# Combine weights of nine units spread by DMA instead of TensorE, group mask on GpSimd, part stores ahead of the even key masks

## The diff under test

Units 23 to 31 no longer take their weights from pC. TensorE writes all combine rows once (two matmuls at unit 12), ScalarE copies them to O, a DMA stores them to DRAM, and for each of the nine units two DMAs spread one row each over 64 partitions into a ring of three slots, CW; VectorE multiplies from there. HID has 13 slots instead of 16. The three steps of the group mask move from VectorE to GpSimd, between the third and the fourth clearing of the value tiles. All part stores are issued ahead of the even key masks; these now copy runs of four heads out of odd masks that are already filled (4,096 bytes at a time and partition, before 512). Some steps move by a unit: the values of block 0, the parts of block 1, the split of weight chunks 2 and 3, the load of chunk 2.

```diff
     UPC = CHUNK * NBLK
-    HID_SLOTS = 16
+    HID_SLOTS = 13
+    SPREAD_SLOTS = 3
+    FIRST_SPREAD = 23
     HH_SLOTS = 4
     ATT_AT = {19: 0, 33: 1}
-    PARTS_AT = 7
+    PARTS_AT = 8
     COMBINE_AT = 6
-    HIGH_AT = {0: 1, 4: 2, 9: 3, 13: 4, 17: 5, 21: 6, 25: 7, 28: 8}
+    HIGH_AT = {0: 1, 5: 2, 10: 3, 13: 4, 17: 5, 21: 6, 25: 7, 28: 8}
     FIRST_WEIGHTED = 10
...
-    V_AT = {5: (0, 0), 6: (0, 1), 20: (1, 0), 21: (1, 1)}
-    ROWS_AT = {10: [("c", 0)], 17: [("m", 0)], 31: [("m", 1)]}
+    V_AT = {6: (0, 0), 7: (0, 1), 20: (1, 0), 21: (1, 1)}
+    ROWS_AT = {10: [("c", 0)], 12: [("w", 0)], 17: [("m", 0)], 31: [("m", 1)]}
     MAX_FROM = {9: 0, 22: 1}
-    MAX_STEP = 2
+    MAX_STEPS = ((2, 2, 2, 2, 2, 2, 1), (2, 2, 2, 2, 2, 2, 1))
     QB = 32
     MAX_FILLS = -(-NT * H // MAX_HEADS)
-    MAX_AT = {n + i: (b, MAX_STEP * i, min(MAX_STEP * (i + 1), MAX_FILLS))
-              for n, b in MAX_FROM.items() for i in range(-(-MAX_FILLS // MAX_STEP))}
+    MAX_AT = {n + i: (b, sum(MAX_STEPS[b][:i]), sum(MAX_STEPS[b][:i + 1]))
+              for n, b in MAX_FROM.items() for i in range(len(MAX_STEPS[b]))}
+    assert all(sum(steps) == MAX_FILLS for steps in MAX_STEPS)
     beside = {n: [] for n in range(UNITS)}
...
         HID = sb("HID", [P, HID_SLOTS, TB])
+        CW = sb("CW", [P, SPREAD_SLOTS, TB])
         HH = sb("HH", [P, HH_SLOTS, TB], f32r)
...
                     n = len(range(rows.start, rows.stop, rows.step or 1))
-                    sp.dma_start(KS[rows, 0, h0:h1, :, :].rearrange("p h s r -> p (h s) r"),
-                                 maskb[rows, :].rearrange("p (a r) -> p a r", a=1)
-                                 .broadcast_to([n, (h1 - h0) * SEQ, L])).then_inc(s_kmd, 16)
+                    sp.dma_start(KS[rows, 0, h0:h1, :, :].rearrange("p (a h) s r -> p a (h s r)", h=RUN_HEADS),
+                                 KS[rows, 1, 0:RUN_HEADS, :, :].rearrange("p (a h) s r -> p a (h s r)", a=1)
+                                 .broadcast_to([n, (h1 - h0) // RUN_HEADS, RUN_HEADS * SEQ * L])).then_inc(s_kmd, 16)
             def load_stacks(b, s):
...
                 if b == 0:
+                    sp.wait_ge(s_kid, 16 * len(sum(K_ROWS, ())))
                     sp.dma_start(KS[STACK, 0, :, s, 0:WIN], stacked(ki_dram)).then_inc(s_kis[s], 16)
...
                                  MT[a * H:(a + 1) * H, :]).then_inc(s_mr, 16)
+            def spread(n):
+                j, b = divmod(n, NBLK)
+                k = n - FIRST_SPREAD
+                if k >= SPREAD_SLOTS:
+                    sp.wait_ge(s_hid, n - SPREAD_SLOTS + 1)
+                for i in range(2):
+                    e = 2 * j + i
+                    sp.dma_start(CW[i * I:(i + 1) * I, k % SPREAD_SLOTS, :],
+                                 cw_dram[b, e:e + 1, :].broadcast_to([I, TB])).then_inc(s_cwl[k % SPREAD_SLOTS], 16)
             def store(b):
...
             sp.dma_start(bias[:, :], gate_bias.rearrange("(a e) -> a e", a=1).broadcast_to([P, E])).then_inc(s_bias, 16)
-            sp.wait_ge(s_mask, 6)
-            fill_even_masks(0, H // 2)
-            fill_even_masks(H // 2, H)
             load_weights(1)
-            store_parts(0, 0)
+            store_parts(0, *range(NPART))
             sp.wait_ge(s_ki, 4)
                 store_rows(ki_dram, kip, a, K_ROWS[a], s_kid)
-            store_parts(0, 1, 2)
+            sp.wait_ge(s_kfirst, 1)
+            fill_even_masks(0, H // 2)
+            fill_even_masks(H // 2, H)
             sp.wait_ge(s_qfill, 2)
             sp.wait_ge(s_pst[0], 16 * NPST)
-            sp.wait_ge(s_kid, 16 * len(sum(K_ROWS, ())))
             for s in range(SEQ):
...
                 sp.dma_start(XR[:, b, :], x_t[b]).then_inc(s_xr, 16)
+            sp.wait_ge(*used("w", 0))
+            sp.dma_start(cw_dram.rearrange("b e t -> (b e) t"), O[0:NBLK * E, :]).then_inc(s_cws, 16)
             max_rows(0)
                 load_stacks(1, s)
+            sp.wait_ge(s_cws, 16)
+            for n in range(FIRST_SPREAD, FIRST_SPREAD + SPREAD_SLOTS + 2):
+                spread(n)
             max_rows(1)
+            for n in range(FIRST_SPREAD + SPREAD_SLOTS + 2, SH * NBLK):
+                spread(n)
             for b in range(NBLK):
...
                     pool.tensor_tensor(pairs[:, :, i], four[:, :, x], four[:, :, y], ALU.add).then_inc(s_rg, 1)
+            def route_group_mask():
+                pool.wait_ge(s_rt, 1)
+                pool.tensor_scalar(GR[:, :, 0:NGRP], GR[:, :, 0:NGRP], TAKEN, None, ALU.is_equal).then_inc(s_rm, 1)
+                pool.wait_ge(s_rm, 1)
+                pool.tensor_tensor(MS[:, :, :].rearrange("p t (g a) -> p t g a", g=NGRP),
+                                   SB_[:, :, :].rearrange("p t (g a) -> p t g a", g=NGRP),
+                                   GR[:, :, 0:NGRP].rearrange("p t (g a) -> p t g a", a=1)
+                                   .broadcast_to([P, NTA, NGRP, E // NGRP]), ALU.mult).then_inc(s_rm, 1)
+                pool.wait_ge(s_rm, 2)
+                pool.tensor_scalar(flat(MS), flat(MS), 0.0, None, ALU.add).then_inc(s_rm, 1)
             def selection():
...
             key_init_parts()
-            def values_cleared():
-                for u in range(SEQ * NQ):
+            def clear_values(u0, u1):
+                for u in range(u0, u1):
                     pool.memset(V[:, u, :], 0.0).then_inc(s_vz, 1)
+            def values_ones():
                 pool.wait_ge(s_vz, SEQ * NQ)
                 if n == 0:
-                    values_cleared()
+                    clear_values(0, 3)
+                    route_group_mask()
+                    clear_values(3, SEQ * NQ)
+                    values_ones()
                 if n == COMBINE_AT:
...
                 last.then_inc(s_fr, 1)
+            def combine_sums(b):
+                dst = fill("w", b)
+                pe.wait_ge(s_sel, 3)
+                pe.wait_ge(*used("c", 0))
+                for a in range(NBLK):
+                    last = nc.tensor.matmul(dst[a * E:(a + 1) * E, :], SEL[:, 0:E * I:I],
+                                            CTP[:, a * TB:(a + 1) * TB], start=True, stop=True)
+                last.then_inc(s_fr, 1)
             def combine_broadcast(n):
                 j, b = divmod(n, NBLK)
-                if j == SH:
+                if j == SH or n >= FIRST_SPREAD:
                     return
...
                         combine_rows(use[1])
+                    elif use[0] == "w":
+                        combine_sums(use[1])
                 casts = list(weighted_at[n])
...
                                                 .rearrange("p (g i d) -> p i g d", g=NG, i=HG), copy)
-                last.then_inc(used("v", b, s)[0], 1)
+                if half == 1:
+                    last.then_inc(used("v", b, s)[0], 1)
             def max_rows(b):
                                      copy).then_inc(used("c", b)[0], 1)
+            def combine_sums(b):
+                act.wait_ge(*ready("w", b))
+                nc.scalar.activation(O[0:NBLK * E, :], front("w", b)[0:NBLK * E, :],
+                                     copy).then_inc(used("w", b)[0], 1)
             def fill_queries(h0, h1):
...
                                      .broadcast_to([P, (h1 - h0) * NT * 2, WIN]), copy).then_inc(s_qfill, 1)
-            def fill_odd_masks(s, h0, h1):
+            def fill_first_masks():
                 act.wait_ge(s_mask, 6)
-                nc.scalar.activation(KS[:, 1, h0:h1, s, :],
+                nc.scalar.activation(KS[:, 1, 0:RUN_HEADS, :, :].rearrange("p h s r -> p (h s) r"),
                                      maskb[:, :].rearrange("p (a r) -> p a r", a=1)
-                                     .broadcast_to([P, h1 - h0, L]), copy).then_inc(s_kmask[s], 1)
+                                     .broadcast_to([P, RUN_HEADS * SEQ, L]), copy).then_inc(s_kfirst, 1)
             def silu(n):
...
             fill_queries(0, H // 2)
+            fill_first_masks()
             act.wait_ge(s_wf, 16)
             nc.scalar.activation(qk_hi[:, :], WF[:, 0:2 * P], copy).then_inc(s_qkh, 1)
-            fill_odd_masks(0, 0, H // 2)
             front_high(0)
...
                 silu(n)
-                if n == 0:
+                if n == 2:
                     load_weights(2)
                     front_part2(1, 1)
+                if n - 1 in V_AT and V_AT[n - 1][0] == 0:
+                    values(*V_AT[n - 1], 1)
                 for use in beside[n]:
                     if use[0] == "v":
-                        values(use[1], use[2])
+                        values(use[1], use[2], 0)
+                        if use[1] > 0:
+                            values(use[1], use[2], 1)
                     elif use[0] == "c":
                         combine_rows(use[1])
+                    elif use[0] == "w":
+                        combine_sums(use[1])
                 for h in highs:
...
                                            imm_value=TAKEN)
-                link(last)
```

(56 more changed lines are left out.)

## What the kernel has to compute

```python
xn = layernorm(x)                                   # x: 32 x 256 x 128
# attention: 16 heads of 8, each query sees a window of 64 keys ending at itself
q, k, v = xn @ Wq.T, xn @ Wk.T, xn @ Wv.T
k_pad, v_pad = concat(last_k_init, k), concat(last_v_init, v)   # 63 rows ahead
attn = softmax(einsum(q, window(k_pad)) * 8 ** -0.5)
a = einsum(attn, window(v_pad)) @ Wo.T
# experts: 32 of width 64, 8 groups of 4; bias only chooses
scores = sigmoid(xn @ gate_w.T); sc = scores + gate_bias
groups = top4(sum of top2(sc in each group)); masked = sc in these groups, else 0
chosen = top8(masked); tkw = 2.5 * scores[chosen] / sum(scores[chosen])
combine = tkw at the chosen experts, else 0         # tokens x 32
h = silu(xn @ w_gate) * (xn @ w_up) * combine       # per expert
f = sum over experts of h @ w_down + shared expert (width 128, no weight)
out = x + a + f
```

## The kernel as it stood

| | before |
|---|---|
| time, median of 3 (lowest to highest) | 144.33 us (144.15 to 145.67) |
| profiled execution: time, span of its slowest core | 144.65 us, 141.7 us |
| TensorE matmul busy, share of the span | 130.7 us, 92% |
| VectorE busy | 95.8 us, 68% |
| ScalarE busy | 90.9 us, 64% |
| GpSimd busy | 85.8 us, 61% |
| DMA packets, bytes | 20,848, 14.76 MB |
| packets under 512 B, under 2 KB | 6,751, 18,910 |
| chain that ended last, by engine | TensorE 72%, VectorE 6%, DMA 6%, ScalarE 4% |

### Profiler output for the unedited kernel

The page is one execution under the profiler, slowest core; times in us unless marked ns, Lnnn a source line. Parts: engine busy times, 40 slices in busy tenths (PEclk is TensorE's granted clock), DMA queues, the critical chain, the costliest instruction groups (busy, mean ns, idle before and its releaser), DMA issues.

```text
span 141.7 us, 4338 instructions; the slowest of 8 cores (140.0 to 142.0 us)
## 1 busy us (share of the span) xinstructions
PE 130.7 (92%) x1744; PEld 98.4 (69%) x1744; DVE 95.8 (68%) x217; ACT 90.9 (64%) x168; POOL 85.8 (61%) x112
## 2 busy tenths in 40 slices
PE   5999987499979999998989999999999998999990
PEld 5988854488757767674767777777776674777770
DVE  4887989965969986456556455577986547437351
ACT  7798755069946535659848797614536458887840
POOL 7867689800898696595764730843745833666630
PEclk9999999658999999999999999999999999999999
DMA  4999994888999810130003672900200000000003
GB/s 106 205 225 217 236 322 134 206 181 149 199 289 249 279 44 0 15 110 0 5 9 116 153 161 65 238 11 5 56 5 0 0 14 5 0 5 5 0 0 148
DMA packets 20848, 14.76 MB, mean 104 GB/s; under 512 B 6751, under 2 KB 18910, under 8 KB 20830
## 3 DMA queue, kind: packets, MB, share of 16 engines
q1 hardware_dynamic: 19822, 11.95, 36.5%
q10 hardware_dynamic: 1008, 2.56, 6.7%
HBM read 9.27 MB, written 3.77 MB: 92 GB/s over the span
## 4 chain that ended last, share of the span: by engine, by line
PE 72%; DVE 6%; DMA 6%; ACT 4%; issue 3%; POOL 3%; SPq 3%; POOLq 0%; ACTq 0%; DVEq 0%
PE pR L686 11%; PE pR L688 10%; PE pR L687 10%; PE pO L686 7%; PE pR L873 6%; PE pC L793 6%; DMA w_raw<-w_experts 6%; PE pO L687 5%; PE pO L688 5%; PE pF L850 5%; PE pF L756 5%; SPq L431 3%; PE pF L736 2%; DVE GR L1219 2%; POOL maskb L618 2%
## 5 line engine op out<-in xcount | busy, mean ns | idle before, releaser
L590 POOL TENSOR_TENSOR HL<-HID,HH 128x512 fp32r<-128x512 f32 x34 | 43.9, 1291 | 36.7 <-ACT HH L1072 36.7
L1064 ACT ACTIVATE SG<-pR 128x512 f32<-128x512 f32 x34 | 20.2, 597 | 34.2 <-PE pR L688 34.1
L686 PE MATMUL pR<-xh,gu_hi 128*128 128x512 f32 x68 | 30.6, 449 | 3.4 <-DVE HID L1268 2.9
L1268 DVE TENSOR_TENSOR HID<-pR,SG 128x512 f32<-128x512 f32 x34 | 23.4, 689 | 10.8 <-PE pR L688 9.4
L1278 DVE TENSOR_TENSOR HID<-HID,pC 128x512 f32<-128x512 f32 x32 | 21.9, 684 | 12.1 <-PE pC L793 12.1
L688 PE MATMUL pR<-xh,gu_lo 128*128 128x512 f32 x68 | 27.5, 405 | 0.0
L687 PE MATMUL pR<-xl,gu_hi 128*128 128x512 f32 x68 | 27.5, 404 | 0.0
L1072 ACT ACTIVATE HH<-HID 128x512 fp32r<-128x512 f32 x34 | 21.4, 628 | 0.0
L1080 ACT ACTIVATE PT<-pF 128x512 f32<-128x512 f32 x32 | 17.6, 597 | 5.4 <-PE pF L850 5.3
L1257 DVE TENSOR_REDUCE NM<-pF 128x5 f32<-128x480 f32 (+1 forms) x26 | 15.8, 644 | 5.3 <-PE pF L756 5.3
L686 PEld LDWEIGHTS pR<-xh,gu_hi 128*128 128x128 f32 x68 | 13.3, 196 | 7.9 <-issue 4.0
(11 more groups left out here) (131 smaller groups left out, 191.1 us busy)
## 6 DMA issues: line engine op xcount, KB each, us to landing
w_raw<-w_experts ACTq DMA_DIRECT2D x6, 384.0 KB, 4.6
QS<-q_dram SPq DMA_DIRECT2D x4, 384.0 KB, 6.7
KS<-k_dram SPq DMA_DIRECT2D x4, 384.0 KB, 8.2
KS<-k_dram SPq DMA_DIRECT2D x4, 288.0 KB, 8.7
k_dram<-KP SPq DMA_DIRECT2D x4, 256.0 KB, 6.4
w_raw<-w_experts SPq DMA_DIRECT2D x2, 384.0 KB, 7.4
KS<-maskb SPq DMA_DIRECT2D x2, 384.0 KB, 6.1
q_dram<-QP SPq DMA_DIRECT2D x2, 384.0 KB, 7.2
```

Source lines behind the costliest of these rows:

```text
L590: pool.tensor_tensor(HL[:, n % HH_SLOTS, :], HID[:, n % HID_SLOTS, :], HH[:, n % HH_SLOTS, :].bitcast(f32), ALU.subtract).then_inc(s_hl, 1)
L686: nc.tensor.matmul(dst, hi, m_hi, start=start, stop=False)
L1064: nc.scalar.activation(silu_at(n), gate_bank(n)[:, :], ACT.Silu).then_inc(s_sg, 1)
L1268: v.tensor_tensor(HID[:, n % HID_SLOTS, :], up_bank(n)[:, :], silu_at(n), ALU.mult).then_inc(s_h1, 1)
```

## Timing with the edit

New time over old: 1.0279, so slower.

The changed kernel takes 148.87 us (median; 147.97 to 149.18) against 144.47 us (144.15 to 145.67) for the kernel before in the same comparison: a ratio of 1.0279, 95% interval 1.0203 to 1.0354. It is slower by 2.8%; 140.7 us was forecast, with 143.9 us as the upper end. Ratios are of fast executions alone, so they need not be quotients of the medians, and the traces of the kernel before and of the one with only its masks moved are of slow executions, in which cores show a lower clock than others.

The account below looks back on a forecast made before the run. TensorE's work was taken to bound the kernel from 37 us, waits for VectorE and the key stack's DMA before; 144.33 - 2.2 (broadcasts, net) - 0.4 (last attention step) - 1.0 (front) = 140.7 us, range 138.2 to 143.9.

Parts of the forecast that it names:

- the landing of the key stack: Before the first maximum matmul: stack expected at about 36 us, so only 1 us of up to 3.1 us is realised.
- a hole in the DMA traffic at 24 to 26 us: Between part stores and stack loads: 2 MB of even masks were to fill this idle DMA stretch.
- The piece size: Even key masks behind the part stores: written in 4 KB pieces instead of 512 B, which would cost some 9 us of all queues.
- The other side: Masks still cost some 9 us, stack lands at about 41 us, TensorE idles, clock falls: about 146.5 us; slower by over 1% 0.10.
- The front gain: Ahead of 37 us: group mask on GpSimd saves 1.4 us of wait and about 1.7 us of clock, together up to 3.1 us.
- early wait: TensorE's 2.01 us wait for VectorE at 24.7 us; some 1.4 us should go with the group mask on GpSimd.
- that dip: Behind the early wait, TensorE's granted clock fell to 0.54 and 0.61 for 4 us, about 1.7 us lost.
- The spread: Behind 37 us: nine broadcasts leave TensorE (2.9 us), two matmuls added (0.65 us); net 2.2 us, plus 0.4 us in last attention step.

## Looking back

### Why the prediction was wrong

The main cause: the transfers of the even key masks, moved from the head of the SyncE queue to a place between the part stores and the stack loads, let the key stack land later, and TensorE waits for it in front of the first maximum matmul. Moving only these transfers, in the kernel before, took it from 143.57 to 149.70 us; moving only them to the front again, in the changed kernel, took it from 1.0279 to 0.9969 times the kernel before.

In the two profiles (slowest core, last projection at 141.87 us after and 137.85 us before, +4.02 us) the sum is:

| | us |
|---|---|
| first maximum matmul starts at 39.67 us in place of 37.09 us | +2.58 |
| TensorE's clock at half its rate behind the wait (the stage up to the first max-row transpose took 23.67 us; with the masks first, at full clock, 21.64 us) | +2.03 |
| the rest of that stage, where the combine rows are written (21.64 us in place of 20.58 us) | +1.06 |
| the stage up to the second max-row transpose (55.12 to 54.30); 0.48 of it by broadcasts gone, 0.34 there with all 32 broadcasts too | -0.82 |
| broadcasts gone inside the second attention step (25.06 to 24.23) | -0.83 |

The second row has a second source: where only the masks were moved, the slowest core fell to half its clock and took 22.78 us for that stage, 2.20 us more than the kernel before, while three cores of the same execution at full clock took 20.57 to 20.74 us.

Point by point:

- **The step that failed was the landing of the key stack.** The forecast was that the stack loads could be issued about a microsecond earlier, and that the stack would be there at about 36 us. The first load was issued at 26.19 us, not 23.42 us: the queue issues in order, and behind the last part store now stood the four key-init stores (2.50 us of issue) and the four mask transfers (3.69 us). Before, the queue had nothing left to issue at 20.3 us and only waited until 23.4 us for the stores to land. With the masks alone back at the front, and the key-init stores still late, the first load was issued at 20.98 us, so it was the masks that held it up. I had counted the masks' bytes as filling a hole in the DMA traffic at 24 to 26 us, and had not counted their issue. They did fill it (0 GB/s before, 277 GB/s after), but the loads came behind them in the queue. The bytes were also taken too high: 2 MB were named, and the four transfers are 1.3 MB. On the slowest core the first maximum matmul started 13.5 us behind the first issue in the changed kernel and 13.7 us in the kernel before, so the whole delay went through. In every core of the changed kernel the first maximum matmul starts between 38.3 and 39.7 us; before, it was 35.0 to 37.1 us. By the Trainium skill, "DMA: Bandwidth & Descriptors", section "Two DMAs through the same engine are not ordered", descriptors of one queue on one DMA engine start in order. The traces show issues and landings and not single descriptors; they are in keeping with it, since with the masks issued at 7.83 us the same loads landed 4.4 us earlier.
- **The piece size was given too much.** It was argued that 4 KB pieces would make late masks cheap. With 512-byte pieces in the late place the kernel took 1.0303 times the time of the kernel before, and with 4 KB pieces 1.0279 times, which cannot be told apart.
- **The other side was named and priced too low.** It said that late masks would let the stack land at 41 us, leave TensorE idle and let its clock fall again, for 146.5 us; slower by over 1% had a chance of one in ten. Its mechanism is what happened. The stack landed at 39.7 us and the time was 148.9 us: the fall of the clock alone costs 2.0 to 2.2 us, and the gain behind it was smaller than assumed.
- **The front gain was real and was all lost in the wait.** With the group mask on GpSimd, TensorE's early wait fell from 2.01 to 0.20 us, and the clock no longer dipped between 28 and 32 us. The forecast tied that dip to the wait, and most of the cores bear it out: in the kernel before all eight waited 1.9 to 2.6 us and all eight dipped, to 0.50 to 0.64 at 28 to 30 us; in the four kernels with the group mask on GpSimd none of 32 cores dipped between 22 and 34 us. But with only the masks moved all eight waited 2.1 us, five dipped and three stayed at 1.00, so the wait does not always bring the dip. The group mask was not put back by itself. TensorE came to the maximum matmul 3.78 us earlier (3.1 us were forecast) and stood there for 7.85 us, where it had been 1.49 us.
- **The spread was mis-sized.** 2.6 us net were forecast. Against the changed kernel with all 32 broadcasts put back, the broadcasts gave back 0.48 us ahead of the last attention step and 0.83 us inside it, 1.31 us in all, and about 1.0 us was taken at unit 12, where the ScalarE copy of the combine rows stands in the path: 0.27 us net. Of the six broadcasts of the last attention step only four stood in the chain before; the first two ran while TensorE waited for ScalarE's first exponentials, so they gave nothing back. With all 32 broadcasts put back the kernel took 1.0319 times the time of the kernel before, which can't be told from 1.0279.
- **One core was read as eight.** In the kernel before, only the slowest core's trace was read, and it is the one core of eight that waited for the stack; the others started their first maximum matmul at 35.0 to 36.8 us without such a wait. With the masks first, six cores took at most 138.6 us where all had taken 140 us or more, yet one waited 3.48 us for its stack, lost clock as well, took 140.8 us, and the kernel stayed at 143.33 us.

What stays open: how much of the delay is the issue and how much the bandwidth. With the masks first the load that ended the wait was issued 4.80 us earlier than in the changed kernel (25.32 and 30.12 us; it followed the first load by 4.3 us, as the loads of the key-init rows waited for their stores), and TensorE started 4.37 us earlier. Nor is it known why the same load lands up to 2.7 us apart on different cores (37.2 to 39.9 us with only the masks moved). No run tried either. The length of the wait alone does not say whether the clock falls: with only the masks moved, cores that waited 2.36 and 2.85 us for the stack fell to 0.50, and cores that waited 2.17, 2.69 and 3.05 us kept 1.00.

### What to carry to other kernels

Before you move transfers in a queue, write down when the first transfer that somebody waits for will be issued: add the issue times of all that now stands ahead of it, as well as their bytes. Fill work that nobody waits for yet belongs at the head of the queue, where it cost nothing here (3.50 us of issue at 7.83 us delayed no store; 3.69 us at 22.37 us went with a loss of 2.8%). Speeding up what leads to a wait pays only if what ends the wait comes earlier too, and a wait that grows can cost clock on top of itself; look for the landing on all cores, since the slowest one sets the time.

### What the runs showed of the hardware

TensorE's clock: in the changed kernel it was at 1.00 while the wait began, at 0.84 at 34 to 36 us, and at 0.50 from 36 us; work resumed at 39.67 us, and the rows still show 0.50 at 42 to 44 us and 0.60 at 44 to 46 us. Half rate is 1.2 GHz in place of 2.4 GHz.

VectorE's weighting product got slower with the new source. One line over the whole kernel, in its two forms (minimum, median, maximum in ns):

```profile
L1350 DVE TENSOR_TENSOR HID<-HID,pC x23: 677/686/689, 46.5 to 110.9; 128x512 f32<-128x512 f32 x23
L1350 DVE TENSOR_TENSOR HID<-HID,CW x9: 676/1217/1787, 114.2 to 132.2; 128x512 f32<-128x512 f32 x9
```

With the weights in a PSUM bank it is always about 686 ns; with both operands in SBUF it is 676 ns at best and 1,787 ns at worst. Timelines of VectorE and GpSimd show which:

```profile
120.26 1.68 DVE L1350 TENSOR_TENSOR HID<-HID,CW 128x512 f32<-128x512 f32 x1
...
122.47 0.68 DVE L1350 TENSOR_TENSOR HID<-HID,CW 128x512 f32<-128x512 f32 x1
```

```profile
120.10 1.30 POOL L633 TENSOR_TENSOR HL<-HID,HH 128x512 fp32r<-128x512 f32 x1 [0.75 <-ACT HH L1141]
123.56 1.27 POOL L633 TENSOR_TENSOR HL<-HID,HH 128x512 fp32r<-128x512 f32 x1 [2.17 <-ACT HH L1141]
```

The product that starts at 120.26 us, just behind a GpSimd subtraction, takes 1.68 us; the one at 122.47 us, with GpSimd idle, takes 0.68 us. By the Trainium skill, "SBUF — State Buffer", section "Who interferes with whom", a VectorE instruction with two SBUF inputs contends with a GpSimd instruction that reads SBUF, over a port pair that only one of them holds at a time; these rows agree. It cost no time here, since in the last attention step VectorE was not what TensorE waited for.

The first step of the group mask was also longer beside GpSimd. On VectorE it took 2.13 us for 128x64 elements (22.71 to 24.84 us), beside a run of GpSimd clearings:

```profile
21.28 3.51 POOL L643 MEMSET V<- 128x544 f32 x7
```

It ended when this run had ended, at 24.79 us, and the two steps behind it, with four times the elements, took 0.42 and 0.48 us. On GpSimd the same first step takes 0.38 us. So most of the 2.13 us was not the step's own work; what held it is not shown, as no run moved the clearings alone.
